# Turning the quantised activations by DMA, with every step written out, in an adaLN feed-forward kernel

**Trace summary.** One profiled execution on the slowest core, in us unless ns is written; L12 is line 12 of the kernel. 1 busy time (PEld: TensorE's weight loads), 2 busy tenths in 40 slices (PEclk: granted clock), 3 DMA queues, 4 the chain that ended last, 5 costly groups with the idle time before them and its releaser, 6 DMA issues.

```text
span 179.7 us, 4202 instructions
## 1 busy us (share of the span) xinstructions
PE 171.5 (95%) x1139; PEld 157.7 (88%) x1139; DVE 147.1 (82%) x343; ACT 137.0 (76%) x268; POOL 121.1 (67%) x234
## 2 busy tenths in 40 slices
PE   7988998999999999999999999999999999999883
PEld 3557887999999999999999999999999999999763
DVE  2669898979988898889987888888898998777982
ACT  2279678977777778887888788888888888888930
POOL 1665996977777877777777788777777786233440
PEclk9999999999999999999999999999999999999999
DMA  5991121123322222222223223221222211213212
GB/s 170 323 355 64 43 77 33 32 59 88 91 88 88 88 88 67 71 67 63 83 88 88 88 88 88 78 67 62 85 68 81 60 58 58 64 58 114 64 34 88
DMA packets 14990, 15.78 MB, mean 88 GB/s; under 512 B 1665, under 2 KB 13826, under 8 KB 14978
## 3 DMA queue, kind: packets, MB, share of 16 engines
q1 hardware_dynamic: 14978, 15.64, 28.0%
HBM read 11.44 MB, written 4.19 MB: 87 GB/s over the span
## 4 chain that ended last, share of the span: by engine, by line
PE 73%; DVE 8%; ACT 6%; DMA 4%; POOL 3%; issue 3%; SPq 1%; DVEq 0%; POOLq 0%
PE ps_x L476 36%; PE ps_out L520 20%; PE ps_h L458 13%; DMA w_raw<-w 4%; PE ps_turn_g L485 2%; DVE gq L749 2%; DVE w_lo L776 1%; DVE g L668 1%; POOL normw_squared L399 1%; ACT gg L642 1%; POOL powers L421 1%; PE ps_turn_h L466 1%; ACT r L626 1%; ACT rr L629 1%; ACT iqT L587 1%
## 5 line engine op out<-in xcount | busy, mean ns | idle before, releaser
L476 PE MATMUL ps_x<-w_hi,xqT 128*128 128x352 f32 x256 | 83.3, 328 | 0.3 <-DVE g L668 0.2
L476 PE MATMUL ps_x<-w_lo,xqT 128*128 128x352 f32 x256 | 82.1, 322 | 0.0
L476 PEld LDWEIGHTS ps_x<-w_hi,xqT 128*128 128x128 f32 x256 | 48.1, 188 | 1.3 <-issue 0.5
L476 PEld LDWEIGHTS ps_x<-w_lo,xqT 128*128 128x128 f32 x256 | 48.1, 188 | 0.1
L520 PE MATMUL ps_out<-w_hi,iqT 128*128 128x256 f32 x180 | 46.3, 294 | 0.5 <-DVE y L767 0.3
L668 DVE SCALAR_TENSOR_TENSOR g<-ps_x,squares,rr 128x704 f32<-128x704 f32 x31 | 29.5, 950 | 17.9 <-ACT rr L629 17.9
L520 PE MATMUL ps_out<-w_lo,iqT 128*128 128x256 f32 x150 | 36.7, 280 | 0.0
L458 PE MATMUL ps_h<-w2c_sb,zT 128*128 128x256 f32 x128 | 34.2, 391 | 0.7 <-DVE squares L720 0.6
L749 DVE SCALAR_TENSOR_TENSOR gq<-g,powers,normw_rows 128x512 int8<-128x512 f32 x64 | 33.2, 560 | 1.7 <-POOL powers L421 1.6
L520 PEld LDWEIGHTS ps_out<-w_hi,iqT 128*128 128x128 f32 x180 | 33.9, 188 | 0.8 <-issue 0.4
L421 POOL TENSOR_TENSOR powers<-squares,exponents 128x3 f32<-128x3 f32 x32 | 27.8, 870 | 9.7 <-DVE squares L681 7.0
(11 more groups left out here) (78 smaller groups left out, 187.4 us busy)
## 6 DMA issues: line engine op xcount, KB each, us to landing
x_res<-x SPq DMA_DIRECT2D x32, 128.0 KB, 2.1
out<-y SPq DMA_DIRECT2D x32, 128.0 KB, 1.7
xT<-x_turned SPq DMA_DIRECT2D x31, 128.0 KB, 2.2
w_raw<-w SPq DMA_DIRECT2D x4, 352.0 KB, 6.6
w_raw<-w SPq DMA_DIRECT2D x2, 384.0 KB, 6.7
normw_rows<-norm_w SPq DMA_DIRECT2D x1, 352.0 KB, 6.3
head_sb<-head SPq DMA_DIRECT2D x1, 321.0 KB, 2.9
w2c_sb<-w_cond SPq DMA_DIRECT2D x1, 256.0 KB, 2.7
```

The source lines that it names most:

```text
L476: last = pe.matmul(ps[:, bank, 0:HB], xqT[:, t.j, k, :], w[:, part, bank, k, :], start=(n == 0), stop=(n == len(parts) - 1))
```

**Timings so far.**

| | before |
|---|---|
| time, median of 3 runs | 181.31 us (181.0 to 181.72) |
| profiled execution, its time | 181.55 us |
| profiled execution, its span | 179.7 us |
| PE busy | 171.5 us (95%) |
| PEld (weight loads) busy | 157.7 us (88%) |
| DVE busy | 147.1 us (82%) |
| ACT busy | 137.0 us (76%) |
| POOL busy | 121.1 us (67%) |
| granted TensorE clock | full in every slice |
| DMA | 15.78 MB, mean 88 GB/s |

**Reference program.**

```python
q_emb = relu(q @ W3 + b3)                               # 128 x 256
h   = relu(((n * v + v.sum(1)) * q_emb[:, None, :]) @ W2 + b2)
xq  = quant(h)                                          # per token: round to -128..127, scale kept aside
x1, x3 = split(xq @ w13.T)                              # 256 -> 2 x 704
inner  = rmsnorm(square(relu(x1)) * x3) * norm_w
iq  = quant(inner)                                      # per token again
out = x + iq @ w2.T                                     # 704 -> 256
```

**Modification.** SyncE asks for the turns: a transposing DMA reads the int8 rows in SBUF as 16-bit pairs and writes them turned to new SBUF buffers, two deep. That holds for the gate rows of tiles 2 to 29 and for the hidden rows of tiles 6 to 31; the rest goes through TensorE as before. ACT copies out of the new buffers. From step 6 on ACT's order within a step becomes r, rr, xqT, iqT, hq, gg, floor; before it was r, rr, xqT, hq, gg, floor, iqT. GpSimd's scaling waits for the first two of the three gate-rounding instructions instead of all three. The loop of four steps is gone: each engine's program is written out for all 32 tiles. Waits on ps_turn_g and ps_turn_h are replaced by waits on the DMA's semaphores, and two waits are added that keep xqT and iqT from being overwritten.

```diff
@@ -40,6 +40,7 @@
 F32R = mybir.dt.float32r
 F16 = mybir.dt.float16
 I8 = mybir.dt.int8
+I16 = mybir.dt.int16
 ALU = mybir.AluOpType
 ACT = mybir.ActivationFunctionType
 AX = mybir.AxisListType
@@ -131,6 +132,10 @@
         gq = sb("gq", [P, 2, 2 * TURNS * P], I8)
+        turned = sb("turned", [P, 2, TURNS, P], I16)
+        turned_hidden = sb("turned_hidden", [P, 2, P], I16)
         iqT = sb("iqT", [P, 2, CHUNKS, P], F32R)
         y = sb("y", [P, 4, D])
@@ -209,8 +214,12 @@
         powers_ready = sem("powers_ready")
         steps_ready = sem("steps_ready")
         inv2_ready = sem("inv2_ready")
+        gq_mostly_ready = sem("gq_mostly_ready")
         gq_ready = sem("gq_ready")
         turn_g_ready = sem("turn_g_ready")
+        turned_ready = [sem(f"turned_ready{j}") for j in range(2)]
+        turned_hidden_ready = [sem(f"turned_hidden_ready{j}") for j in range(2)]
+        turn_asked = sem("turn_asked")
         iqT_ready = sem("iqT_ready")
         out_ready = sem("out_ready")
         y_ready = sem("y_ready")
@@ -230,7 +239,9 @@
         LAST = TILES - 1 + DOWN_BEHIND
-        LOOP_FROM, LOOP_TO = 4, TILES - 2 - SUM_AHEAD
+        FULL_FROM = 6
+        DMA_FROM, DMA_TO = 2, TILES - 2
+        HIDDEN_DMA_FROM = FULL_FROM
         class Tile:
@@ -289,17 +300,33 @@
         def is_last(t):
             return t.first_is(TILES - 1)
+        def by_dma(t):
+            return not isinstance(t.i, int) or DMA_FROM <= t.index < DMA_TO
+        def turns_before(t):
+            return t.index + 1 if t.index < DMA_TO else t.index + 1 - (DMA_TO - DMA_FROM)
+        def wait_turned(engine, t):
+            if by_dma(t):
+                engine.wait_ge(turned_ready[t.j], (t.i * (UNROLL // 2) + (t.c // 2 + 1) - DMA_FROM // 2) * 16)
+            else:
+                engine.wait_ge(turn_g_ready, turns_before(t))
+        def hidden_by_dma(t):
+            return not isinstance(t.i, int) or t.index >= HIDDEN_DMA_FROM
+        def wait_turned_hidden(engine, t):
+            if hidden_by_dma(t):
+                engine.wait_ge(turned_hidden_ready[t.j], (t.i * (UNROLL // 2) + (t.c // 2 + 1) - HIDDEN_DMA_FROM // 2) * 16)
+            else:
+                done(engine, turn_h_ready, t)
         def slot(t):
             return t.j if t.ahead(2).live else t.j + 2
         def run(engine, step):
-            for s in range(LOOP_FROM):
-                step(Tile(0, s))
-            rounds = (LOOP_TO - LOOP_FROM + 1) // UNROLL
-            with engine.Fori(0, rounds) as i:
-                for c in range(LOOP_FROM, LOOP_FROM + UNROLL):
-                    step(Tile(i, c))
-            for s in range(LOOP_FROM + UNROLL * rounds, LAST + 1):
+            for s in range(LAST + 1):
                 step(Tile(0, s))
         block = ctx.enter_context(nc.Block())
@@ -342,6 +369,16 @@
                 if t.live:
                     done(sp, y_ready, t)
                     sp.dma_start(out_t[bass.ds(t.index, 1), :, :], y[:, slot(t), :]).then_inc(y_stored[t.j], 16)
+                t = s.ahead(ROUND_AHEAD)
+                if t.live and hidden_by_dma(t):
+                    done(sp, hq_ready, t)
+                    sp.sem_inc(turn_asked, 1)
+                    sp.dma_start_transpose(turned_hidden[:, t.j, :], hq[:, t.j, :].bitcast(I16)).then_inc(turned_hidden_ready[t.j], 16)
+                t = s.ahead(-1)
+                if t.live and by_dma(t):
+                    done(sp, gq_ready, t)
+                    sp.sem_inc(turn_asked, 1)
+                    sp.dma_start_transpose(turned[:, t.j, :, :], gq[:, t.j, :].bitcast(I16)).then_inc(turned_ready[t.j], 16)
                 t = s.ahead(1 - DOWN_BEHIND)
                 if t.live and t.ahead(2).live:
                     done(sp, y_ready, t.ahead(-2))
@@ -375,7 +412,8 @@
                     pool.wait_ge(qemb_n_ready, 1)
                 if not t.before(SCALE_AHEAD + DOWN_BEHIND):
-                    done(pool, gq_ready, t.ahead(-SCALE_AHEAD - 1))
+                    done(pool, gq_mostly_ready, t.ahead(-SCALE_AHEAD - 1))
                 x_loaded(pool, t)
                 done(pool, h_ready, t.ahead(-UNROLL))
                 pool.tensor_tensor(zT[:, t.q, :, :, :], xT[:, t.q, :, :, :], qemb_n[:, :, batches].unsqueeze(3).to_broadcast([P, KD, PER, N]),
@@ -539,8 +577,9 @@
                 if cond.live:
                     condition(s.ahead(2) if s.first_is(0) else cond)
                 if s.ahead(TURN_AHEAD).live and not filling:
-                    turn_hidden(s.ahead(TURN_AHEAD))
-                if s.ahead(-TURN_BEHIND).live and not s.first_is(TILES + 1):
+                    if not hidden_by_dma(s.ahead(TURN_AHEAD)):
+                        turn_hidden(s.ahead(TURN_AHEAD))
+                if s.ahead(-TURN_BEHIND).live and not s.first_is(TILES + 1) and not by_dma(s.ahead(-TURN_BEHIND)):
                     turn_gated(s.ahead(-TURN_BEHIND))
                 if s.ahead(-DOWN_BEHIND).live:
                     down(s.ahead(-DOWN_BEHIND))
@@ -575,17 +614,24 @@
             def hidden_normed(t):
                 scale_known(act, t)
-                done(act, turn_h_ready, t.ahead(-2))
+                if not t.before(2):
+                    wait_turned_hidden(act, t.ahead(-2))
                 act.activation(hq[:, t.j, :], hb[:, t.j, :], ACT.Relu, scale=scale_of(t)).then_inc(hq_ready, 1)
             def leave_turn_hidden(t):
-                done(act, turn_h_ready, t)
-                act.activation(xqT[:, t.j, :, :], turn_h.bitcast(I8).rearrange("p (n k) -> p k n", k=KD), ACT.Copy).then_inc(xqT_ready, 1)
+                wait_turned_hidden(act, t)
+                done(act, x3_ready, t.ahead(-2))
+                pairs = turned_hidden[:, t.j, :] if hidden_by_dma(t) else turn_h
+                act.activation(xqT[:, t.j, :, :], pairs.bitcast(I8).rearrange("p (n k) -> p k n", k=KD), ACT.Copy).then_inc(xqT_ready, 1)
             def leave_turn(t):
-                done(act, turn_g_ready, t)
+                wait_turned(act, t)
+                done(act, out_ready, t.ahead(-2))
+                pairs = turned[:, t.j, :, :].rearrange("p k n -> p (k n)") if by_dma(t) else turn_g
                 act.activation(iqT[:, t.j, :, :].rearrange("p (k b) n -> p k b n", b=2),
-                               turn_g.bitcast(I8).rearrange("p (k n b) -> p k b n", k=TURNS, b=2), ACT.Copy).then_inc(iqT_ready, 1)
+                               pairs.bitcast(I8).rearrange("p (k n b) -> p k b n", k=TURNS, b=2), ACT.Copy).then_inc(iqT_ready, 1)
             def last_step(t):
@@ -632,8 +678,15 @@
                     hidden_normed(s.ahead(TURN_AHEAD))
                 if s.ahead(TURN_AHEAD).live:
                     leave_turn_hidden(s.ahead(TURN_AHEAD))
-                if s.ahead(ROUND_AHEAD).live and not s.first_is(0):
+                if s.first_is(1):
                     hidden_normed(s.ahead(ROUND_AHEAD))
+                full = not s.before(FULL_FROM) and s.live
+                if full:
+                    leave_turn(s.ahead(-TURN_BEHIND))
+                    if s.ahead(ROUND_AHEAD).live:
+                        hidden_normed(s.ahead(ROUND_AHEAD))
                 t = s
                 if t.live:
@@ -643,7 +696,10 @@
                     done(act, ss_ready, t)
                     lowest = (QUANT_FLOOR / QMAX) ** 2
                     act.activation(floor[:, t.j:t.j + 1], ss[:, t.j:t.j + 1], ACT.Copy, scale=lowest, bias=lowest * NORM_EPS).then_inc(floor_ready, 1)
-                if s.ahead(-TURN_BEHIND).live:
+                if s.ahead(ROUND_AHEAD).live and not s.before(2) and not full:
+                    hidden_normed(s.ahead(ROUND_AHEAD))
+                if s.ahead(-TURN_BEHIND).live and not full:
                     leave_turn(s.ahead(-TURN_BEHIND))
                 if s.first_is(0):
                     round_down(1)
@@ -742,14 +798,15 @@
                 done(dve, powers_ready, t)
                 if t.first_is(0):
                     dve.wait_ge(normw_loaded, 16)
-                if t.before(DOWN_BEHIND + 1):
-                    done(dve, turn_g_ready, t.ahead(-2))
+                if not t.before(2):
+                    wait_turned(dve, t.ahead(-2))
                 last_pairs = gq[:, t.j, PAIRED:].rearrange("p (n b) -> p b n", b=2)
                 for out, cols in ((gq[:, t.j, 0:PAIRED], slice(0, PAIRED)), (last_pairs[:, 0, :], slice(PAIRED, PAIRED + P))):
                     part = dve.scalar_tensor_tensor(out=out, in0=g[:, t.j, cols], scalar=powers[:, t.j, 0:1], in1=normw_rows[:, cols],
                                                     op0=ALU.mult, op1=ALU.mult)
                     if is_last(t) and cols.start == 0:
                         part.then_inc(gq_half_ready, 1)
+                part.then_inc(gq_mostly_ready, 1)
                 cols = slice(PAIRED + P, H)
                 twice = lambda m: m.unsqueeze(1).to_broadcast([P, 2, HALF])
```

**Estimate beforehand.** TensorE was taken as the limit: 5.2 to 6.5 us from its turns plus 1.2 us from writing out gave 6.4 to 7.7 us, less about 1 us for waits. Predicted 175.0 us, 8 times in 10 between 172.0 and 184.0.

**After the run.** Change in run time: +3.5%.

The changed kernel takes 187.38 us (median of 4 runs, 186.65 to 188.83) against 181.16 us for the kernel before (180.57 to 181.72, 4 runs): a ratio of 1.035, 95% interval 1.028 to 1.043. The profiled execution took 186.65 us, its span 184.8 us, 5.1 us more than before.

The account below looks back on a forecast made before the run.

Parts of the forecast that it names:

- TensorE is the limit, and each tile loses 0.20 to 0.25 us of it: Steady part: TensorE busy throughout, other engines with free time; removing its turns saves 5.2 to 6.5 us over 26 tiles.
- A turn by DMA lands in 2 to 3 us: DMA turns of 32 KB (hidden) and 96 KB (gated), judged against a plain 128 KB load landing in 2.1 us.
- The turns land in time, narrowly: Between two ACT operations: hq ends 3.3 us after r, leaving the hidden turn some 3.1 us; both turns expected in time.
- The strongest way to the other side: Ring xqT, iqT, hq, turn: a 4 us turn makes tiles 5.6 us, time about 199 us; slower overall given 0.30.
- Writing the steps out saves 1.2 us: At each loop round's start: 0.2 us removed, six times, 1.2 us in all.
- Some tiles wait now and then, about 1 us in all: Across the tiles: about 1 us subtracted from the summed gain for tiles that wait now and then.

**Why the prediction was wrong.**

It forecast 175.0 us, within 172 to 184, and the kernel took 187.38 us where the one before took 181.16. The main cause of the outcome is a ring that the change closes. ACT copies the turned gate row (iqT) just ahead of rounding the next hidden row (hq); SyncE asks for the hidden turn, which waits for hq, ahead of the gate turn; and the next iqT waits for that gate turn. Going round takes 0.75 us from iqT to hq, 0.5 for hq, 0.1 to SyncE, 1.2 for the hidden turn's request and 2.3 for the gate turn, 4.9 us a tile, nearly the 5.0 that TensorE needed with all its turns. That takes away the gain. The loss comes from delays that the ring passes on whole: five tiles of 5.5 to 6.8 us add 5.9 us. With only ACT's order put back, so that iqT no longer stands ahead of hq, the kernel took 176.44 us, 10.9 us less. With only the hidden turn put back on TensorE, so that nothing stands ahead of the gate turn, it took 177.92 us. The new order with all turns on TensorE took 180.77 us, the same as before. So neither the order nor the turns by DMA cost time by themselves; with both turns asked for on one queue, one after the other, they do.

Point by point:

- TensorE is the limit, and each tile loses 0.20 to 0.25 us of it: right for the kernel before, and right in size. With ACT's order put back a tile takes 4.76 us, against 5.00 in the kernel whose steps are written out and whose turns stay on TensorE: 0.24 us. In the changed kernel TensorE was no longer the limit, so this gain did not reach the time.
- A turn by DMA lands in 2 to 3 us: right, 2.3 us from request to landing for both kinds. ACT waited only 2.3 us in all for hidden rows.
- **The turns land in time, narrowly: this step failed.** It worked out the time between a row's end and its use for the hidden row alone, with hq 2.8 us after r as before, and took the gate row along without a count. The hidden row was in time, though hq now came 3.7 us after r, behind an iqT that waits. For the gate row it left out that the request stands in SyncE's program behind the hidden turn's, which waits for hq and then holds the queue for 1.11 us: the row was rounded at 93.96 us, asked for at 95.57 and landed at 97.91, 0.8 us after ACT was free for iqT.
- The strongest way to the other side was named as a ring through the hidden turn, of 1.6 us plus the turn. That one, at 3.9 us with the measured 2.3, did not set the pace. The kernel became slower through the ring next to it, which passes through both requests and needs no turn slower than a plain load.
- Writing the steps out saves 1.2 us: wrong. It was counted for six rounds where five run, and it was read from ACT, which takes 4.93 us within a round and 5.12 at its start. TensorE, which set the pace, took 5.00 to 5.01 us a tile at a round's start as elsewhere, so there was nothing to save: measured by itself the writing out changes nothing (181.07 against 181.16 us).
- Some tiles wait now and then, about 1 us in all: much too small, as the five long tiles show. In the ring a delay is passed on whole: a gate turn of 4.2 us instead of 2.3 made its tile 1.9 us longer. With ACT's order put back three gate turns still take 3.8 to 4.2 us and requests hold the queue for up to 1.93 us, yet no tile after the first few exceeds 5.04 us. In the three longest tiles a packet of instructions is on a DMA engine while the gate turn takes 3.5 to 4.2 us. With the loop back the long tiles went from all but its first round, but the ring grew to 5.0 us and the kernel gained only 1.6 us, at 185.79 us; what starts the long tiles is not shown: an instruction packet is likely for four of them, while one tile of 5.5 us had its delay before any packet passed.

**What to carry to other kernels.**

When work moves from an engine to a DMA, follow the request and not only the transfer: list the order in which the issuing queue takes its requests, add what each one waits for and how long it holds the queue, and see whether the chain comes back to where it began. An order of operations that is free while every engine answers for itself can close a ring once two of them share a queue. Where a ring sets the pace, the slack that swallows chance delays is gone too, and they add up.

**What the runs showed of the hardware.**

A transposing DMA from SBUF to SBUF landed in the median 2.3 us after its issue, for 32 KB and for 96 KB alike, as long as a plain 128 KB load. But it held SyncE's queue for 1.11 to 1.20 us in the usual case, where a plain one held it for 0.42 to 0.57 (start us, us, queue, line):

```profile
94.34 1.11 SPq L376 DMA_TRANSPOSE turned_hidden<-hq  x1
95.57 1.20 SPq L381 DMA_TRANSPOSE turned<-gq  x1
96.82 0.57 SPq L385 DMA_DIRECT2D x_res<-x  x1
97.45 0.42 SPq L339 DMA_DIRECT2D xT<-x_turned  x1
97.91 0.43 SPq L371 DMA_DIRECT2D out<-y  x1
```

Five requests occupy 3.7 of the queue's 4.9 us.

Writing the steps out, with the turns on TensorE, changed nothing (0.997, 0.992 to 1.002), and with the turns on the DMA and ACT's old order it was worth 3.6 us over the loop (176.44 against 180.04 us), for a reason that stays open. The Trainium skill, in "Runtime: NRT & Kernel Launch", section "Instruction fetch mechanics", says that instructions are streamed in 16 KiB blocks at a cost that is mostly hidden. The kernel before with its steps written out agrees: nine packets on q8, 0.15 MB together, and no long tile in its steady part. In the changed kernel, where a gate turn is on the ring, the fetches and four of the five long tiles coincide. With ACT's old order the three gate turns of 3.8 to 4.2 us also coincide with such a packet and lengthen no tile; no run isolates whether the packets cause them.
